# Expert tiles of 256 tokens with the hidden features as rows, the first matrix brought in tile by tile, and another bank order in the batch attention

### What does this kernel compute?

```python
x = _layernorm(x + linear_attention(x))
x = _layernorm(x + cross_attention(x, ctx_1024))
x = _layernorm(x + ffn(x))
# ffn
ln1_out = _layernorm(h, ln1_weight, ln1_bias)
hidden_after_attn = h + proj(attention over the axis of 16, 16 heads, 4 key/value heads)
x = _layernorm(hidden_after_attn, ln2_weight, ln2_bias).reshape(-1, H)
gate = jax.nn.softmax(jnp.einsum('th,eh->te', x, router_weight), axis=-1)
top_probs, top_idx = jax.lax.top_k(gate, 2)                       # 8 experts
h_mid = jax.nn.gelu(jnp.einsum('th,ehf->etf', x, moe_w1))         # 256 -> 512
expert_out = jnp.einsum('etf,efh->eth', h_mid, moe_w2)            # 512 -> 256
moe_out = jnp.einsum('eth,et->th', expert_out, weights)
return hidden_after_attn + moe_out.reshape(S, B, H)
```

### Which lines change?

The expert tile is 256 tokens (a pair of rows on each partition), so there are 39 tiles. In `up` the matrix is the stationary operand and the tokens are the moving one, so the hidden values come out with features as rows and the four transposes back (`turn_hidden`) go. The split first matrices are stored to DRAM once (SyncE, 8 x 1 MB) and GpSimd loads the tile's own 1 MB into one of two buffers. Every scatter of results becomes two. In the batch attention the banks are handed out in another order, and GpSimd's scatters and other work there are arranged differently. The final load's rows lie elsewhere in SBUF, and a constant matrix is made later. The diff, cut to its core:

```diff
-SEGMENT = TOKENS + P
+PAIR = 2
+WIDE = PAIR * P
+SEGMENT = TOKENS + WIDE
...
-MOE_TILES = 2 * TOKENS // P + E - 1
+MOE_TILES = 2 * TOKENS // WIDE + E - 1
...
-        for what, g, parts in (("s", n, 2), ("kv", n + 1, 1), ("q", n + 1, 2), ("p", n, 2), ("x", n + 2, 2), ("o", n, 2),
+        for what, g, parts in (("s", n, 2), ("q", n + 1, 2), ("kv", n + 1, 1), ("x", n + 2, 2), ("p", n, 2), ("o", n, 2),
...
             if there(n - 3):
-                scatter(n - 3, range(0, 3))
-            root(n - 1)
+                bank_of.wait_full(pool, "s", n, 1)
+                scatter(n - 3, range(0, 5))
             residual(n - 1)
             if there(n - 3):
-                scatter(n - 3, range(3, NI))
-        scatter(GROUPS - 3, range(0, 3))
+                scatter(n - 3, range(5, 6))
+            root(n - 1)
+            if there(n - 3):
+                scatter(n - 3, range(6, 2 * NI))
+        scatter(GROUPS - 3, range(0, 6))
         root(GROUPS - 1)
-        scatter(GROUPS - 3, range(3, NI))
-        scatter(GROUPS - 2, range(NI))
-        scatter(GROUPS - 1, range(NI))
+        scatter(GROUPS - 3, range(6, 2 * NI))
+        scatter(GROUPS - 2, range(2 * NI))
+        scatter(GROUPS - 1, range(2 * NI))
...
-    xm = [part(xh2[0], i * ROW, ROW) for i in range(2)]
-    xm_t = [part(xh2[0], 2 * ROW + i * C * P, C, P) for i in range(2)]
-    x_hi, x_lo = ([place(f"x_{name}{i}", at + i, [P, C, P], F32R) for i in range(2)] for name, at in (("hi", 64), ("lo", 66)))
-    hid_hi, hid_lo = ([place(f"hid_{name}{i}", at + 2 * i, [P, K4, P], F32R) for i in range(2)] for name, at in (("hi", 76), ("lo", 80)))
-    hid = [keep["w_proj"][:, 2 * i:2 * i + 2, :].rearrange("p r d -> p (r d)") for i in range(2)]
-    ym = [keep["w_qkv2"][:, i, 0:D] for i in range(2)]
+    xm = [part(xh2[0], i * PAIR * ROW, PAIR, ROW) for i in range(2)]
+    xm_t = [place(f"xm_t{i}", 80 + 2 * i, [P, C, WIDE]) for i in range(2)]
+    x_hi = [place(f"x_hi{i}", 28 + 2 * i, [P, C, WIDE], F32R) for i in range(2)]
+    x_lo = [place(f"x_lo{i}", 80 + 2 * i, [P, C, WIDE], F32R) for i in range(2)]
+    w1_own = [place(f"w1_own{i}", 8 * i, [P, 2 * C, F], F32R) for i in range(2)]
+    hid = [place(f"hid{i}", 64 + 4 * i, [P, K4, WIDE]) for i in range(2)]
+    hid_hi = [place(f"hid_hi{i}", 72 + 4 * i, [P, K4, WIDE], F32R) for i in range(2)]
+    hid_lo = [place(f"hid_lo{i}", 64 + 4 * i, [P, K4, WIDE], F32R) for i in range(2)]
+    ym = [keep["w_proj"][:, PAIR * i:PAIR * (i + 1), :] for i in range(2)]
...
-    y_first = [place(f"y_first{i}", 32 * i, [P, FULL, D]) for i in range(2)]
-    y_last = w1[:, 0:4, :].rearrange("p (i a) (b d) -> p i (a b) d", i=2, d=D)
+    y_whole = w1[:, :, :].rearrange("p a (b d) -> p (a b) d", d=D)
+    y_first, y_last = place("y_first", 32, [P, FULL, D]), place("y_last", 16, [P, TILES - FULL, D])
...
+    def store_w1(sp, e):
+
+        sp.wait_ge(weights.split["w1"], e + 1)
+        for i, part_of in enumerate((w1_hi, w1_lo)):
+            sp.dma_start(dram["w1_parts"][e, :, i * C:(i + 1) * C, :].bitcast(F32), part_of[:, e * C:(e + 1) * C, :].bitcast(F32)).then_inc(w1_stored, 16)
...
-            wait_apart(pool, s["y_ready"], turn * 2 + par + 1)
-            nc.gpsimd.indirect_dma_start(
-                out=dram["results"], out_offset=bass.IndirectOffsetOnAxis(ap=home[par][:, 0:1], axis=0),
-                in_=ym[par], in_offset=None).then_inc(ym_out[par], 16)
-
+            for k in range(PAIR):
+                wait_apart(pool, s["y_ready"], turn * 2 * PAIR + (par * PAIR + k + 1))
+                nc.gpsimd.indirect_dma_start(
+                    out=dram["results"], out_offset=bass.IndirectOffsetOnAxis(ap=home[par][:, k:k + 1], axis=0),
+                    in_=ym[par][:, k, :], in_offset=None).then_inc(ym_out[par], 16)
+
+        def load_w1(t, par):
+            expert = pool.value_load(expert_i[0:1, bass.ds(t, 1)], min_val=0, max_val=E - 1)
+
+            wait(pool, s["h_mm"], 2 * (t - 1))
+            nc.gpsimd.dma_start(w1_own[par][:, :, :], dram["w1_parts"][bass.ds(expert, 1), :, :, :].rearrange("e p c f -> p (e c) f"))\
+              .then_inc(w1_in[par], 16)
+
+        pool.wait_ge(s["table_ready"], 1)
+        pool.wait_ge(w1_stored, 2 * E * 16)
+        load_w1(0, 0)
+        load_w1(1, 1)
+        load_w1(2, 0)
         send(0, 0)
+        load_w1(3, 1)
         send(0, 1)
-        with pool.Fori(0, LAST // 2 - 1) as j:
+        with pool.Fori(0, LAST // 2 - 2) as j:
+            load_w1(j * 2 + 4, 0)
             send(j + 1, 0)
+            load_w1(j * 2 + 5, 1)
             send(j + 1, 1)
+        load_w1(LAST, 0)
+        send(LAST // 2 - 1, 0)
+        send(LAST // 2 - 1, 1)
         send(LAST // 2, 0)
...
-        def gelu(t, par):
-            act.wait_ge(s["h_mm"], t + 1)
-            wait(act, s["t_mm"], 2 * (t - 1))
-            nc.scalar.activation(hid[par], p_h[par][:, :], ACT.Gelu_apprx_tanh).then_inc(s["hid_ready"], 1)
-
-        def hid_high(t, par):
+        def hidden(t, par):
             wait(act, s["y_mm"], t - 1)
             for half, cs in enumerate(HALVES):
-                act.wait_ge(s["t_mm"], 2 * t + half + 1)
-                nc.scalar.activation(hid_hi[par][:, cs, :], p_t[half], ACT.Copy).then_inc(s["hid_high"], 1)
+                act.wait_ge(s["h_mm"], 2 * t + (half + 1))
+                nc.scalar.activation(hid[par][:, cs, :], p_h[par][half], ACT.Gelu_apprx_tanh).then_inc(s["hid_ready"], 1)
+                act.wait_ge(s["hid_ready"], 2 * t + (half + 1))
+                nc.scalar.activation(hid_hi[par][:, cs, :], hid[par][:, cs, :], ACT.Copy).then_inc(s["hid_high"], 1)
 
         def first(turn, t, par):
             x_copy(0, 0)
             x_copy(1, 1)
+            hidden(0, 0)
             step(turn, t, par)
 
         def step(turn, t, par, more=True):
-            gelu(t, par)
-            hid_high(t, par)
             if more:
                 x_copy(t + 2, par)
+            hidden(t + 1, 1 - par)
 
         def end(turn, t, par):
-            gelu(t, par)
-            hid_high(t, par)
+            pass
 
...
+            split_hidden(0, 0)
             copy_token(1, 0)
-            split_hidden(t, par)
-            split_x(t + 2, par)
+            split_x(2, 0)
+            split_hidden(1, 1)
 
         def step(turn, t, par, more=True):
             y_gated(turn if par else turn - 1, t - 1, 1 - par)
             gates_and_homes(t + 1, 1 - par)
             if more:
                 copy_token(turn + 1, par)
-            split_hidden(t, par)
-            if more:
                 split_x(t + 2, par)
+            split_hidden(t + 1, 1 - par)
 
         def end(turn, t, par):
             y_gated(turn if par else turn - 1, t - 1, 1 - par)
-            split_hidden(t, par)
             y_gated(turn, t, par)
 
...
-        def pairs(hi, lo, w_hi, w_lo, per, expert):
-            own_hi, own_lo = (w[:, bass.ds(expert * per, per), :] for w in (w_hi, w_lo))
-            return [((hi[:, c, :], lo[:, c, :]), (own_hi[:, c, :], own_lo[:, c, :])) for c in range(per)]
-
-        def up(t, par, expert):
+        def up(turn, t, par):
+            pe.wait_ge(w1_in[par], turn * 16 + 16)
             pe.wait_ge(s["x_split"], t + 1)
-            wait(pe, s["hid_ready"], t - 1)
-            split_products(nc, p_h[par][:, :], pairs(x_hi[par], x_lo[par], w1_hi, w1_lo, C, expert))\
-                .then_inc(s["h_mm"], 1)
-
-        def turn_hidden(t, par):
-            pe.wait_ge(s["hid_ready"], t + 1)
-            wait(pe, s["hid_split"], 2 * t)
+            wait(pe, s["hid_ready"], 2 * (t - 1))
+            own_hi, own_lo = (w1_own[par][:, i * C:(i + 1) * C, :] for i in range(2))
             for half in range(2):
-                for c in range(K4 // 2):
-                    cols = slice((half * K4 // 2 + c) * P, (half * K4 // 2 + c + 1) * P)
-                    ins = nc.tensor.transpose(p_t[half][:, c, :], hid[par][:, cols], const["identity"][:, :])
-                ins.then_inc(s["t_mm"], 1)
+                for j in range(K4 // 2):
+                    cols = slice((half * K4 // 2 + j) * P, (half * K4 // 2 + j + 1) * P)
+                    ins = split_products(nc, p_h[par][half][:, j, :], [
+                        ((own_hi[:, c, cols], own_lo[:, c, cols]), (x_hi[par][:, c, :], x_lo[par][:, c, :])) for c in range(C)])
+                ins.then_inc(s["h_mm"], 1)
 
         def down(t, par, expert):
-            wait(pe, s["y_ready"], t - 1)
-            parts = pairs(hid_hi[par], hid_lo[par], w2_hi, w2_lo, K4, expert)
-            for half, cs in enumerate(HALVES):
-                pe.wait_ge(s["hid_split"], 2 * t + half + 1)
-                ins = split_products(nc, p_y[par][:, 0:D], parts[cs], start=(half == 0), stop=(half == 1))
+            wait(pe, s["y_ready"], PAIR * (t - 1))
+            pe.wait_ge(s["hid_split"], 2 * t + 2)
+            own_hi, own_lo = (w[:, bass.ds(expert * K4, K4), :] for w in (w2_hi, w2_lo))
+            for k in range(PAIR):
```

(124 more changed lines are left out.)

39 lines of the change are left out of this document (19 added, 20 removed).

### What did one profiled run look like?

The page is one execution under the profiler, slowest core; times in us unless marked ns, Lnnn a source line. Parts: engine busy times, 40 slices in busy tenths (PEclk is TensorE's granted clock), DMA queues, the critical chain, the costliest instruction groups (busy, mean ns, idle before and its releaser), DMA issues.

```text
span 756.2 us, 19161 instructions
## 1 busy us (share of the span) xinstructions
PE 649.3 (86%) x5188; PEld 543.1 (72%) x5189; DVE 531.7 (70%) x1855; ACT 389.3 (51%) x921; POOL 310.1 (41%) x439
## 2 busy tenths in 40 slices
PE   6799999999962889999866308999999999999992
PEld 4679998988841667777655207888888888888740
DVE  2468788788752766878876567777777777777684
ACT  1455566566535646556543704555555555555334
POOL 0246776776632002566558741222222222322232
PEclk9999999999975999999986557999999999999996
DMA  6344434433311000111112231222222222222593
GB/s 206 90 122 121 140 102 128 138 103 113 100 23 28 1 3 2 43 57 47 51 50 74 84 127 51 71 72 83 70 70 73 81 70 70 82 72 70 175 400 141
DMA packets 47789, 68.13 MB, mean 90 GB/s; under 512 B 10656, under 2 KB 34592, under 8 KB 47744
## 3 DMA queue, kind: packets, MB, share of 16 engines
q1 hardware_dynamic: 39104, 46.01, 20.6%
q0 software_dynamic: 6480, 17.87, 6.3%
q10 hardware_dynamic: 2160, 3.68, 1.3%
HBM read 40.21 MB, written 23.12 MB: 84 GB/s over the span
## 4 chain that ended last, share of the span: by engine, by line
PE 54%; DVE 15%; issue 9%; POOL 8%; ACT 5%; another core or an unknown queue 2%; DMA 1%; SPq 1%; POOLq 0%; DVEq 0%; ACTq 0%
PE half_bank L145 9%; PE half_bank L147 9%; PE half_bank L146 9%; PE half_bank L1947 5%; PE half_bank L1476 4%; POOL at_rstd L456 3%; PE half_bank L1928 2%; PE at_p_q_s L784 1%; POOL shared_x_lo L461 1%; DVE region_prob L1267 1%; DVE region_h_rows L1289 1%; DVE ba_top L1264 1%; DVE region_en_small L155 1%; PE half_bank L1400 1%
## 5 line engine op out<-in xcount | busy, mean ns | idle before, releaser
L1754 POOL DMA_INDIRECT results<-all_w_qkv,ex_home x71 | 68.4, 963 | 203.2 <-DVE all_w_qkv L1891 199.3
L1787 ACT ACTIVATE region_hid_hi<-half_bank 128x256 fp32r<-128x256 f32 x142 | 46.9, 381 | 79.1 <-PE half_bank L1947 79.1
L145 PE MATMUL half_bank<-region_w_hi,region_hid_hi 128*128 x284 | 82.0, 289 | 0.0
L969 POOL DMA_INDIRECT dispatched<-all_xh,all_slot_u x64 | 66.7, 1042 | 36.3 <-DVE all_slot_u L1342 19.3
L147 PE MATMUL half_bank<-region_w_hi,region_hid_lo 128*128 x284 | 79.9, 281 | 0.0
L146 PE MATMUL half_bank<-all_w,region_hid_hi 128*128 x284 | 79.8, 281 | 0.0
L1891 DVE TENSOR_SCALAR all_w_qkv<-half_bank,ex_gate 128x256 f32<-128x256 f32 x71 | 34.3, 484 | 48.0 <-PE half_bank L147 47.4
L1774 ACT ACTIVATE all_xh<-half_bank,all_ln_b,all_ln_w 128x128 f32<-128x128 f32 x142 | 57.8, 468 | 19.4 <-PE half_bank L1928 19.4
L145 PE MATMUL half_bank<-region_w_hi,region_x_hi 128*128 x142 | 63.2, 445 | 0.5 <-DVE region_x_lo L1876 0.5
L1781 ACT ACTIVATE all_w_proj<-half_bank 128x512 f32<-128x512 f32 x71 | 42.6, 599 | 40.0 <-PE half_bank L147 40.0
L145 PEld LDWEIGHTS half_bank<-region_w_hi,region_hid_hi 128*128 128x128 f32 x284 | 53.5, 188 | 10.8 <-issue 7.8
(11 more groups left out here) (261 smaller groups left out, 1820.4 us busy)
## 6 DMA issues: line engine op xcount, KB each, us to landing
all_xh<-dispatched SPq DMA_DIRECT2D x71, 130.5 KB, 2.1
all_w<-in_moe_w_dram SPq DMA_DIRECT2D x32, 256.0 KB, 3.0
region_y_first<-results SPq DMA_DIRECT2D x12, 512.0 KB, 12.7
all_resid<-at_x SPq DMA_DIRECT2D x32, 128.5 KB
shared_x_t<-in_x_t_dram SPq DMA_DIRECT2D x16, 256.0 KB, 4.1
at_x_tok<-in_x_dram SPq DMA_DIRECT2D x16, 256.0 KB, 4.2
out_dram<-all_w ACTq DMA_DIRECT2D x4, 512.0 KB, 3.5
ck_ctx_t<-in_ctx_t_dram SPq DMA_DIRECT2D x4, 308.0 KB, 7.4
```

Source lines behind the costliest of these rows:

```text
L145: nc.tensor.matmul(out, a_hi, b_hi, start=(start and i == 0), stop=False)
L969: nc.gpsimd.indirect_dma_start(out=dram["dispatched"], out_offset=bass.IndirectOffsetOnAxis(ap=keep["slot_u"][g % SENDS][:, u, k:k + 1], a ...
L1754: nc.gpsimd.indirect_dma_start(out=dram["results"], out_offset=bass.IndirectOffsetOnAxis(ap=home[par][:, 0:1], axis=0), in_=ym[par], in_of ...
L1787: nc.scalar.activation(hid_hi[par][:, cs, :], p_t[half], ACT.Copy).then_inc(s["hid_high"], 1)
```

### How fast was the old version?

| what | value |
|---|---|
| median of three executions | 758.21 us |
| the profiled execution | 757.95 us |
| its span in the profile | 756.2 us |
| PE busy | 649.3 us (86%) |
| DVE busy | 531.7 us (70%) |
| ACT busy | 389.3 us (51%) |
| POOL busy | 310.1 us (41%) |
| HBM read, written | 40.21 MB, 23.12 MB |
| mean granted clock of TensorE | 0.924 |

### What was expected?

The prediction took the expert stage to be bound by the loop through GpSimd's load of the first matrix, 7.5 us a tile. From 758 us, 22 later at the last real tile and 5 gained at the end gave 775, range 746 to 800.

### Faster or slower?

The edit cost 9.2% of the run time.

The changed kernel takes 827.49 us (median of 10; 823.92 to 830.80) against 757.74 us for the kernel before: a ratio of 1.0921, 95% interval 1.0897 to 1.0945. Nine of the ten executions of the kernel before took 755.87 to 759.26 us; the tenth, a slow one, took 1318.82 us and does not count in the ratio. The profiled execution has a span of 828.1 us against 756.2 us, so 71.9 us have to be found.

What follows compares the result with a forecast made beforehand.

Steps and rivals of the forecast that it cites:

- TensorE's own work: Expert stage: 6.2 us a tile, 242 us for 39 tiles against about 254 for 71, a gain of about 12 us.
- The load reaches TensorE: Expert stage: the first matrix for tile t+3 lands about 9.5 us after tile t's second product; TensorE wants it after 6.5.
- 3.5, 1.3, 3.0 and 1.9 us: Expert stage load: both scatters out 3.5, number read and load issued 1.3, landing 3.0 as for 256 KB, other 0.75 MB 1.9.
- The loop of two tiles: Expert stage: 9.5 us plus one first and one second product, 5.6 us, makes 15.1 us, 7.5 a tile against 6.2.
- The last real tile: End of the expert stage: about the 36th of 39, before about the 68th or 69th of 71, ending some 22 us later.
- The first loads: Start of the expert stage: the first loads' effect on the time was put at zero.
- The bank order: Batch attention: the new order of handing out banks was put at zero.
- The end gains 5 us: Kernel's end: tiles behind the last real one hide more of the results' load, but their 1 MB loads compete; 5 us credited.
- If the matrix came in time: Expert stage, other side: issue and landing hidden, matrix within 6.5 us, about 741 us; faster by over 2% had chance 0.2.

### Why was the prediction wrong: right mechanism, a loop priced at full clock, and a start priced at zero?

The main cause of the measured outcome is GpSimd's order. It issues the 1 MB load of the first matrix for tile t+3 only behind the two scatters of tile t, so TensorE stands still for about 2.8 us in every second tile, and its clock then falls to half for most of the next product. With the load moved ahead of the scatters and nothing else changed, the kernel took 749.2 us, ratio 0.983 (0.978 to 0.989) to the kernel before, against 1.092 for the change as made.

- **TensorE's own work falls to 6.2 us for a tile of 256, 12 us less in all.** Right. With the load moved ahead, a tile takes 6.14 us, TensorE is busy without a gap, and from the first expert product to the first load of results it is 239.8 us against 253.2 before: 13.4 less.
- **The load reaches TensorE about 9.5 us after the second product's end, where it is wanted after 6.5 us.** Right as measured. From the gating (563.75 us) to the first matmul of the waiting product (573.12 us) it is 9.4 us: 3.7 us to the issue of the load, 5.4 us to its landing and 0.3 us to the start. The terms of the forecast itself (3.5, 1.3, 3.0 and 1.9 us) add up to 9.7. The Trainium skill, page "DMA: Bandwidth & Descriptors", section "Anatomy of one DMA — SWDGE (gpsimd) path", gives 2.0 us plus the bytes at 436 GB/s for one such transfer. That would be an estimated 4.4 us for 1 MB; the median measured here is 5.3 us, and the measurement decides.
- **The loop of two tiles closes with one first and one second product at 5.6 us: 15.1 us, 7.5 a tile.** This is the step that failed by most. The loop takes 16.9 us. The product behind the stand takes 4.4 us (573.12 to 577.51), not 2.8, since most of its matmuls start 0.21 us apart, at the lower clock. The forecast put TensorE at rest for 3 us in each turn, and still priced the matmul behind the rest as in a stage that never rests. With 24 unneeded transposes in the gap the clock stayed at 1.00, the turn took 15.45 us and the kernel 804.9 us, a ratio of 1.062 (1.056 to 1.067) in place of 1.092: the fall of the clock costs about 23 us, or 21.2 by the stage alone in the profiles. The turn of 15.45 us is close to what the forecast's own terms give when they are added exactly (9.7 us and 48 matmuls at 0.12 us, 5.8 us, so 15.5), where it wrote 15.1. The Trainium skill, page "TensorE: Matmul & The Clock Gate", section "HAM oscillation — how this bites in real kernels", describes a similar pattern, a wait for a transfer in each turn of a loop after which every turn starts cold. The trace agrees that the clock falls once in each turn with a wait, but here the product starts at full clock (0.12 us apart from 573.3 us) and falls 1 us later.
- **The last real tile is the 36th and ends 22 us later.** Too low. The routing fills 37 tiles, and from the first product to the last real tile's results it is 65.2 us longer. Of the 43 us missing, the clock makes 21, the tile more about 8, and the turn of 15.45 in place of 15.1 us about 6. The forecast's own numbers, 36 tiles at 7.5 against 68.5 at 3.58, give 25 us in place of 22, another 3; the last 5 or so are not assigned.
- **The first loads cost nothing.** Wrong, and put at nothing without a reason. The first expert product starts at 466.4 us in place of 455.6, 10.8 us later; 8.5 of these lie behind the attention's last scatter, the other 2.3 within what differs from one profile to the next. The two first loads were issued just ahead of the last tail rows (the empty rows behind each expert's tokens, for which the first tile waits), and these took 8.6 us to land in place of 2.0. With the two loads held back they landed after 2.8 us, but the product then waited for its own matrix, started at 463.0 us, and the kernel's ratio of 1.085 (1.078 to 1.092) can't be told from 1.092. So the load's place at the start costs either way.
- **The bank order is worth nothing.** Right to the resolution of these runs. That part alone in the kernel before gave 0.997 (0.995 to 1.000).
- **The end gains 5 us.** Right within 1 us. From the first load of results to the end it is 43.3 us in place of 47.4.
- **If the matrix came in time, about 741 us.** The run with the load moved ahead took 749.2 us. Its stage was as fast as this assumed. Its start was as late as that of the change, with the first product at 468.2 us.

Put together, 65.2 + 10.8 - 4.1 = 71.9 us, where the forecast had 22 + 0 - 5 = 17. Neither miss alone explains the result: 775 us and the 23 of the clock are 798, and it takes the start and the shortfalls of the stage to come to 827.

### What carries over to other kernels?

An engine's queue is a dependency. A load placed behind an instruction that waits for a result starts only when that result is there, however early its buffer is free; so put prefetches ahead of the stores of the same turn, and count the loop from result to issue to landing to result. And where such a loop leaves TensorE at rest in each turn, expect that the work behind the rest may run at the lower clock, and price it from rows at that clock, not from rows of a stage that is always busy. Look as well at what is on its way at the moment of the first big prefetch: a small transfer on the critical path can be held up by it.

### What did the runs show of the hardware?

- A stand of 2.8 us once in 16.9 us, with TensorE busy for all the rest, came with a fall of the granted clock to 0.50 (0.54 in the mean of the 3 us from 574 us). The fall came about 1 us after TensorE had started again (574.2 us, start at 573.1), so the work that paid for it was the useful work. With the stand filled by 24 unneeded transposes the granted clock was 1.00 in every stretch looked at from 480 to 785 us, a gain of about 23 us in 827.
- A small transfer's landing can be stretched by large ones issued just before it. The last tail rows (261 KB), issued at 450.6 us behind two 1 MB loads issued at 448.7 and 449.9 us, took 8.6 us, and 2.8 us without those in front.
- With the load moved ahead, the DMA engines brought in 1 MB for each tile beside rows and scatters, 256 GB/s in all at a share of 0.76, and TensorE never waited for it. The traffic, three and a half times the 73 GB/s of the kernel before, was no bound there.
